# Conditional low-rank FFN: an earlier load of step 1's B factors, a seventh warm-up multiplication, and four pairs of rank matmuls one tile sooner

**Profiler page.** One profiled execution on the slowest core, in us unless ns is written; L12 is line 12 of the kernel. 1 busy time (PEld: TensorE's weight loads), 2 busy tenths in 40 slices (PEclk: granted clock), 3 DMA queues, 4 the chain that ended last, 5 costly groups with the idle time before them and its releaser, 6 DMA issues.

```text
span 119.6 us, 1980 instructions
## 1 busy us (share of the span) xinstructions
PE 114.3 (96%) x728; PEld 105.0 (88%) x728; DVE 58.4 (49%) x104; ACT 47.6 (40%) x94; POOL 41.0 (34%) x60
## 2 busy tenths in 40 slices
PE   6799999979999999999999999999999999999991
PEld 6678889858889999988889999988889999999990
DVE  4681879699966241125336244325336035526121
ACT  4554619934983321123773324123333103323100
POOL 2032178999989420207375004707000020000000
DMA  3997989999685016114100015114200001111121
GB/s 86 368 257 242 300 270 384 366 370 321 164 248 221 5 35 193 38 47 153 66 5 0 0 36 146 40 49 127 92 0 0 0 9 40 44 44 44 44 93 44
DMA packets 8748, 14.93 MB, mean 125 GB/s; under 512 B 1042, under 2 KB 5138, under 8 KB 8738
## 3 DMA queue, kind: packets, MB, share of 16 engines
q1 hardware_dynamic: 8018, 13.49, 35.2%
q10 hardware_dynamic: 720, 1.31, 3.2%
HBM read 12.70 MB, written 2.10 MB: 124 GB/s over the span
## 4 chain that ended last, share of the span: by engine, by line
PE 87%; POOL 4%; ACT 3%; DMA 3%; DVE 0%; issue 0%; POOLq 0%
PE bank_o L732 36%; PE bank_h L627 30%; PE bank_o L728 5%; PE bank_h L661 5%; PE bank_o L627 5%; POOL b_stack L276 4%; DMA x_raw<-in_x_t 3%; PE bank_low L678 2%; ACT hid L379 2%; PE bank_o L751 1%; PE bank_low L627 1%; PE bank_h L704 1%; ACT b_stack L367 1%; PE bank_o L742 1%; ACT xT L357 1%; PE bank_o L693 0%
## 5 line engine op out<-in xcount | busy, mean ns | idle before, releaser
L732 PE MATMUL bank_o<-wcat,hid 128*128 128x272 f32 x336 | 45.1, 289 | 0.0
L732 PEld LDWEIGHTS bank_o<-wcat,hid 128*128 128x128 f32 x336 | 43.4, 188 | 0.0
L627 PE MATMUL bank_h<-xT,wiT 128*128 128x512 f32 x156 | 41.6, 410 | 0.7 <-ACT xT L357 0.7
L627 PEld LDWEIGHTS bank_h<-xT,wiT 128*128 128x128 f32 x156 | 29.6, 199 | 6.5 <-ACT xT L357 1.0
L475 DVE SCALAR_TENSOR_TENSOR hid<-bank_h,hid 128x512 fp32r<-128x512 f32 x26 | 17.3, 687 | 14.1 <-ACT hid L379 14.1
L379 ACT ACTIVATE hid<-bank_h 128x512 fp32r<-128x512 f32 x26 | 14.8, 597 | 18.8 <-PE bank_h L661 18.5
L552 DVE TENSOR_TENSOR o_sb<-bank_o,x_nat 128x256 f32<-128x256 f32 x16 | 6.7, 423 | 19.3 <-PE bank_o L751 17.2
L276 POOL TENSOR_TENSOR b_stack<-b_raw,b_stack 32x1024 fp32r<-32x1024 f32 x6 | 14.3, 2391 | 3.9 <-ACT b_stack L367 3.8
L661 PEld LDWEIGHTS bank_h<-low_stack,b_stack 128*128 128x128 f32 x52 | 8.7, 189 | 2.4 <-DVE low_stack L475 1.0
L267 POOL CAST a_stack<-a_raw 128x192 fp32r<-128x192 f32 x8 | 3.4, 421 | 20.5 <-DMA a_raw<-in_rec_a 20.5
L402 ACT ACTIVATE rank_sb<-bank_o 128x64 fp32r<-128x64 f32 x14 | 3.2, 225 | 18.0 <-PE bank_o L732 18.0
(11 more groups left out here) (58 smaller groups left out, 105.5 us busy)
## 6 DMA issues: line engine op xcount, KB each, us to landing
b_raw<-in_rec_b SPq DMA_DIRECT2D x8, 512.0 KB, 4.8
x_nat<-in_x_n SPq DMA_DIRECT2D x4, 512.0 KB, 5.8
out<-o_sb SPq DMA_DIRECT2D x16, 128.0 KB, 1.7
x_raw<-in_x_t SPq DMA_DIRECT2D x6, 256.0 KB, 3.0
w_raw<-in_wo_t SPq DMA_DIRECT2D x4, 256.0 KB, 5.4
w_raw<-in_wi_t ACTq DMA_DIRECT2D x3, 256.0 KB, 4.5
a_raw<-in_rec_a SPq DMA_DIRECT2D x8, 96.0 KB, 2.8
bo_raw<-in_rec_bo SPq DMA_DIRECT2D x8, 96.0 KB, 4.0
```

The costliest lines, as they stand in the source:

```text
L627: nc.tensor.matmul(up_bank(q, m)[:, :], wiT_at(sw, k, m), xT[q % 2][sx][:, k, :], start=start, stop=False)
L732: last = nc.tensor.matmul(bank_o[g % NO][:, 0:WIN], hid[q % 2][sh][:, m, tok], wcat[sw][:, m, win], start=(m == 0 and i == 0), stop=(m == ...
```

**Old kernel.**

| | before |
|---|---|
| median of three runs | 121.5 us |
| the profiled execution | 121.4 us |
| its span | 119.6 us |
| PE busy | 114.3 us (96%) |
| PE weight load busy | 105.0 us (88%) |
| DVE busy | 58.4 us (49%) |
| ACT busy | 47.6 us (40%) |
| POOL busy | 41.0 us (34%) |
| granted TensorE clock | 1.0 |
| PE on the chain of work that ended last | 87% |
| POOL b_stack L276 on that chain | 4% |

**Computes.**

```python
x = hidden_states                      # [8, 256, 256]
hidden_i = einsum('bsd,fd->bsf', x, wi)
hidden_i += 2 * einsum('bsr,fr->bsf', einsum('bsd,rd->bsr', x, common_wi_a), common_wi_b)
hidden_i += _expert_lora(x, expert_ids, experts_wi_a, experts_wi_b)
hidden_i = relu(hidden_i)
hidden_o = einsum('bsf,df->bsd', hidden_i, wo)
hidden_o += 2 * einsum('bsr,dr->bsd', einsum('bsf,rf->bsr', hidden_i, common_wo_a), common_wo_b)
hidden_o += _expert_lora(hidden_i, expert_ids, experts_wo_a, experts_wo_b)
return x + hidden_o

def _expert_lora(x, expert_ids, Wa, Wb):
    low = einsum('bsd,brd->bsr', x, Wa[expert_ids])
    return 2 * einsum('bsr,bor->bso', low, Wb[expert_ids])
```

**Change tried.** Five edits. One more multiplication of zeros at the start (`WARM_UP` 7 in place of 6). SP issues the load of the expert ids ahead of the first weight piece and no longer behind it. SP reads only the ids of step 1 ahead of its A loads, each beside its load, and those of steps 2 and 3 later; the loads of common weights and of B of step 1 follow sooner. ACT makes the high parts of B of step 1 behind evictions 1 and 3 of up 0 in place of 3 and 5. TensorE runs the rank matmuls of tiles 0 to 3 of up 0 behind main tile 5 in place of tile 6.

```diff
-    WARM_UP = 6
+    WARM_UP = 7
...
+            sp.dma_start(idt[:, :], ids.rearrange("(o n) -> o n", o=1)).then_inc(ids_in, 16)
             for k in range(KD):
                 sp.dma_start(w_raw[:, 0, k * 2 * P:(k + 1) * 2 * P], wi_t[0][:, k * 2 * P:(k + 1) * 2 * P]).then_inc(wi0_in[k], 16)
-                if k == 0:
-                    sp.dma_start(idt[:, :], ids.rearrange("(o n) -> o n", o=1)).then_inc(ids_in, 16)
             sp.wait_ge(ids_in, 16)
             expert = []
             for n in range(PAIR):
                 expert.append(sp.value_load(idt[0:1, n:n + 1], min_val=0, max_val=E - 1))
                 load_a(0, n)
             load_b(0)
-            expert += [sp.value_load(idt[0:1, n:n + 1], min_val=0, max_val=E - 1) for n in range(PAIR, B)]
             load_x(1)
-            for b in range(PAIR):
-                load_a(1, b)
+            for n in range(PAIR):
+                expert.append(sp.value_load(idt[0:1, PAIR + n:PAIR + n + 1], min_val=0, max_val=E - 1))
+                load_a(1, n)
             sp.wait_ge(common_zero, 1)
             for i in range(3):
                 sp.dma_start(common_raw[i * BLK:i * BLK + R, :], common).then_inc(common_in, 16)
...
                 sp.dma_start(w_raw[:, i, :], wo_t[i]).then_inc(wo_in[i], 16)
+            expert += [sp.value_load(idt[0:1, n:n + 1], min_val=0, max_val=E - 1) for n in range(2 * PAIR, B)]
...
                 for m in range(MF):
                     hidden_hi(0, m)
-                    if m in (3, 5):
-                        split_b_hi(1, m // 2 - 1)
+                    if m in (1, 3):
+                        split_b_hi(1, m // 2)
...
                 up_main(0, 5)
-                up_main(0, 6)
                 for m in range(4):
                     up_lora(0, m)
+                up_main(0, 6)
                 up_main(0, 7)
```

**Forecast.** TensorE was taken to bound the kernel, with one wait of 0.83 us on POOL where the change acts. Removing it gave 121.5 - 0.8 = 120.7, rounded to 120.6 us, range 118.9 to 121.3.

**Effect.** Run time went down by 1.2%.

The changed kernel took 120.03 us, the median of four runs (119.69 to 120.44), beside 121.42 us before (121.27 to 121.69): ratio 0.988, 95% interval 0.985 to 0.991, or 1.4 us less. A later repeat gave 0.989 (0.986 to 0.993). The prediction was 120.6 us, 118.9 to 121.3; the time lies in the range, and the move is larger than the sum that was thought likeliest. Ratios here leave out the runs more than 1.5% above the fastest run of their kernel, most of which show a granted TensorE clock that fell for a stretch; where single runs, ranges or medians are given, those are in.

The account below looks back on a forecast made before the run.

Parts of the forecast that it names:

- the sum that was thought likeliest: Whole kernel: 121.5 - 0.8 = 120.7 us, rounded to 120.6; a possible earlier full pace of TensorE was left out.
- The wait of 0.83 us goes, and this is the gain of 0.8 us.: TensorE before the first rank matmuls of up 1: the whole 0.83 us wait on POOL goes, saving 0.8 us.
- B is loaded 2.5 us sooner, so POOL ends near 23.5.: POOL's low parts of step 1's B: load some 2.5 us earlier than 14.06, one of three counts for ending near 23.5.
- The rank matmuls one tile sooner, and ACT's parts of B sooner, start POOL sooner.: Up 0: evictions begin 1.4 to 1.5 us sooner and ACT makes high parts two evictions sooner, so POOL starts sooner.
- The rank matmuls moved up need low_stack at about 16, it is ready at 14.97, so they cost nothing.: Rank matmuls moved up in up 0: low_stack is ready at 14.97, needed at about 16, so no cost.
- Step 1's low_stack near 24.9, TensorE arrives at 25.19.: First rank matmuls of up 1: low_stack, ready at 25.45 before, comes near 24.9, ahead of TensorE at 25.19; whole wait goes.
- The seventh warm-up may close the gap and bring up to 1.7 us, one chance in three.: Start: 0.49 us warm-up fits idle 0.71; earlier full pace may return up to 1.7 us, one chance in three.

**Why the prediction was right in its range and wrong in its sum.**

**The main cause.** In both kernels 93.6 us pass from the first rank matmuls of up 1 to the end, so the time is set by when these matmuls start: at 26.02 us before, at 24.60 after. They need three things: TensorE free for them, step 1's low_stack (made by DVE), and POOL's low parts of step 1's B factors. The last of the three sets the start, which follows it within 0.2 us. From the profiles, in us:

| kernel | TensorE there | low_stack | POOL's B | matmuls start |
|---|---|---|---|---|
| before | 25.19 | 25.45 | 25.88 | 26.02 |
| changed, first profile | 24.19 | 24.54 | 23.55 | 24.60 |
| changed, second profile | 23.92 | 24.09 | 25.66 | 25.81 |
| before, ids load first | 22.93 | 23.17 | 24.57 | 24.72 |
| before, ids load first and seventh warm-up | 23.06 | 23.31 | 24.27 | 24.41 |
| before, seventh warm-up | 24.81 | 25.16 | 26.59 | 26.73 |
| changed, both start edits undone | 24.65 | 24.29 | 25.09 | 25.24 |

The change gains 1.4 us because it brings all three forward. TensorE comes sooner since it reaches its full pace about 4.9 us sooner: before, main matmuls of 512 columns start every 426 ns until 9.5 us into the span; after, every 227 to 236 ns from 4.7 us on, but for three. That saves 1.59 us of its time ahead of these matmuls. This pace alone gains nothing: the seventh warm-up multiplication alone brought it 2.5 us sooner in its profile, POOL's part came late, and the ratio was 1.001 (0.998 to 1.005). The earlier loads and the new order without the start gain little: 0.997 (0.994 to 1.000).

The edit that brings both is the load of the expert ids ahead of the first weight piece. x is there 0.6 us sooner, and SP, which waits for the ids, issues its next loads 1.76 us sooner (3.01 in place of 4.77). Alone on the kernel before it gave a ratio of 0.992 (0.988 to 0.995), and 0.989 in the six of twelve runs whose granted clock didn't fall. Together with the seventh warm-up multiplication, and with none of the other edits, it gave 0.989 (0.986 to 0.991), as much as the whole change (0.988). Undone alone in the changed kernel, it left 0.993 (0.991 to 0.996). The gain isn't firm: in the second profile A of step 1 landed late, TensorE stood 1.89 us for POOL, and only 0.21 us was left.

**"The wait of 0.83 us goes, and this is the gain of 0.8 us."** This is the term that failed. With both start edits undone, the earlier loads and the new order brought about 0.4 us, and TensorE still stood 0.59 us; the full pace came 1 us sooner in that profile too, so not even all of this need be theirs. In the first profile of the changed kernel the wait on POOL is gone, but TensorE stands 1.37 us in three other places, against 0.83 before. That the time fell in the range is owed to the start, which the sum had left out.

**"B is loaded 2.5 us sooner, so POOL ends near 23.5."** POOL did end at 23.55 in the first profile (18.71 + 4.84), and at 25.66 in a second profile of the same kernel; with six warm-up multiplications it was 24.54. The load's issue, which came 1.9 us sooner (12.19 for 14.06), isn't what POOL waits for. POOL works through A of step 1, the common weights and B of step 1 in one row, which took 10.4 to 11.4 us from the start of A to its end in every profile but one, and what mainly sets its end is when A of step 1 lands. Issued sooner, A took longer: 2.7 us from issue to landing in the kernel before, 3.5 in the first profile after and 6.8 in the second. POOL began it at 14.46 before, and at 12.75 and 15.23 in the two profiles after. Loading A ahead of x of step 1 only moved POOL's wait to the common weights.

**"The rank matmuls one tile sooner, and ACT's parts of B sooner, start POOL sooner."** Before, POOL did stand 0.45 us for ACT's high parts, which come behind evictions that TensorE's pace sets. With the ids load first alone, in the old order, this wait is gone as well: the faster start removes it. With these two edits undone the changed kernel was at least as fast, 0.984 (0.979 to 0.989) against 0.989 (0.986 to 0.993) in its repeat.

**"The rank matmuls moved up need low_stack at about 16, it is ready at 14.97, so they cost nothing."** So it was in the first profile. In the second TensorE was there at 14.1 and stood 0.73 us for a low_stack that was ready at 14.76. The spare time was that of the slow start.

**"Step 1's low_stack near 24.9, TensorE arrives at 25.19."** low_stack came at 24.54, well foreseen, but with the faster start TensorE was there at 24.19 and stood 0.41 us for it. A term that was harmless at the old pace set the end of the wait at the new one.

**"The seventh warm-up may close the gap and bring up to 1.7 us, one chance in three."** The size was right (1.59), but it is TensorE's time and not the kernel's, and the edit that was to bring it isn't the one that the gain needs. The seventh multiplication alone gave 1.001 (0.998 to 1.005), and the changed kernel with six was as fast as with seven (120.14 us, ratio 0.988). What the prediction did not see is that the ids load also decides when x lands: by 3.6 us in all ten profiles with the ids load first, and not before 3.85 in the four others. The first weight piece is then issued 0.42 us later; that this is why x lands sooner was not tested.

**What was not foreseen.** Two costs took part of the gain back in the first profile. The second piece of the first weights landed late, and TensorE waited 0.64 us for its split; in most other profiles of the same start it didn't. And DVE's split of the common weights met POOL's. Before, and then after:

```profile
16.96 0.29 DVE L505 TENSOR_SCALAR common_st<-common_raw 96x256 fp32r<-96x256 f32 x1 [0.60 <-DMA common_raw<-in_common]
17.28 1.14 DVE L475 SCALAR_TENSOR_TENSOR common_st<-common_raw,common_st 32x256 fp32r<-32x256 f32 x1
```

```profile
15.19 1.12 DVE L505 TENSOR_SCALAR common_st<-common_raw 96x256 fp32r<-96x256 f32 x1
16.34 2.57 DVE L475 SCALAR_TENSOR_TENSOR common_st<-common_raw,common_st 32x256 fp32r<-32x256 f32 x1
```

DVE works in order, so its low parts of hid began late, which is the 0.32 us wait and, through low_stack, the 0.41.

**What stays open.** How the start edits set the pace isn't settled. Each kernel has one profile here, the changed one two. Of ten profiles with the ids load first, eight are at full pace by 5.2 us and two, which begin main matmuls at 4.33 and 4.73, only from 6.6; of four with the ids load in its old place, the two with seven warm-up multiplications are there from 5.1 and 7.0, the two with six from 8.5 and 9.5. So the seventh may move it there, which so few profiles don't show. Neither the time of the first main matmul nor the gap ahead of it separates them cleanly. Nor is it known what makes A of step 1 land at 12.6 us in one profile of the changed kernel and at 15.1 in the other.

**What to carry to other kernels.**

A time at which work starts and its count per stretch tell a pace that busy shares hide; look for it at the start before costing waits behind it. Cost an instruction's start as the last of all that it needs, its own engine among them: here neither a faster TensorE nor earlier loads brought much without the other. A wait that an engine's in-order row of work sets doesn't move with one load or one input of that row: find which item the row itself stands for. Where such a wait is fixed, put other work of the waiting engine in its place: moving one main tile of 1.39 us ahead of the rank matmuls brought 121.6 to 119.0 us together with the faster start and the earlier loads, where moving A, the common weights or DVE's split once more brought nothing.

**What the runs showed of the hardware.**

- A DVE instruction on SBUF operands that begins inside a long POOL instruction lasts about until that one ends. DVE's part of 96x256 took 0.29 us where it began ahead of POOL's, and 1.12 and 2.46 us inside one; its part of 32x256 took 0.44 us, against 2.44 to 2.58; its x splits 1.43 us for two, against 4.06. Evictions of hid, which DVE reads in part from PSUM, kept 0.69 us each beside the same POOL work. By the Trainium skill, page "GPSIMD Engine Reference", section "Specifications", POOL shares its SBUF interfaces with DVE, with contention for DVE instructions that use two ports or have two SBUF inputs; the traces here agree, and show that the DVE instruction can last as long as POOL's.
- The granted clock fell to 0.50 behind waits of 1.79 us (near 25 to 28.3 us, in the kernel with the ids load first alone), 1.92 us (the seventh warm-up alone) and 4.62 us. In other profiles waits of 1.57 and 1.89 us passed without it. In the first of these six main matmuls took 2.76 us in place of 1.54, and runs of this kernel with the fall took 121.49 to 122.49 us, those without 119.95 to 120.55. Runs with a mean granted clock of 0.986 or less: 1 of 73 of the kernel before, 6 of 12 with the ids load first alone, 6 of 12 with the seventh warm-up alone, 1 of 10 of the changed kernel, none of 6 with the main tile moved into the wait. By the Trainium skill, page "TensorE: Matmul & The Clock Gate", section "What's actually happening", the low clock is the idle state and activity releases it; the start and these falls agree.
- The profile's granted clock reads 1.00 at the start, where matmuls came every 426 ns, the pace of the low level. Only start to start shows it.
- An issue 3.3 us sooner brought a 96 KB load in no sooner: A of step 1, issued at 11.61 and used at 14.46 before, was issued at 8.31 and used at 15.23 in the second profile of the changed kernel (landed at 14.33 and 15.10), where the transfer engines' busy share was 0.99 to 1.07 from 8.5 to 11.5 us, against 0.55 to 0.89 from 11 to 14 us before.
